# Expert stage: the eight single tiles placed between the pairs instead of at the end, with a ring of five row buffers

## What was changed

The tiles stay the same: 32 pairs and 8 singles. The loop now goes over turns of ten tiles, of which the fifth and the tenth are singles, so that after every four pairs stands one single; the first turn is unrolled, three turns are in the loop, and only the last two slots of the pipeline stand behind it. The ring of row buffers (and of their metadata) grows from four to five. `halves`, `granules` (how many halves stand ahead of a tile) and the entry in the table are worked out from the place in the turn. The expert's number is loaded in every step, where the singles had theirs loaded ahead of the stage.

```diff
--- before.py
+++ after.py
@@ -60,9 +60,10 @@
             if number is None or lag <= number < n + lag:
                 back = -((u - lag) // turn)
                 f(i - back if back else i, (u - lag) % turn)
-    for k in range(4):
+    head = max(4, turn)
+    for k in range(head):
         slot(k // turn, k % turn, k)
-    with eng.Fori(4 // turn, alike // turn) as i:
+    with eng.Fori(head // turn, alike // turn) as i:
         for u in range(turn):
             slot(i, u)
     for k in range(alike // turn * turn, n + lags):
@@ -88,8 +89,12 @@
     CAP = T + P
     ROW = C + 16
     COMB, TOK = C, C + E
-    assert PAIRS % 4 == 0
-    RING = 4
+    RING = 5
+    TURN = 2 * RING
+    SINGLE = (RING - 1, TURN - 1)
+    EACH = 2 * TURN - len(SINGLE)
+    FIRST = [2 * u - sum(x < u for x in SINGLE) for u in range(TURN)]
+    assert PAIRS % 8 == 0 and PAIRS // 8 * len(SINGLE) == SINGLES
     VW = D + 1
     NHC = HB * VW
     PIECE = HC * C
@@ -257,23 +262,26 @@
         def last_group(i, u):
             return isinstance(i, int) and 2 * i + u == NG - 1
 
-        def halves(j):
-
-            return 1 if isinstance(j, int) and j >= PAIRS else 2
-
-        def granules(j):
-
-            return PAIRS + j if isinstance(j, int) and j >= PAIRS else 2 * j
-
-        held = {}
-
-        def expert_of(eng, name, j):
-
-            if not (isinstance(j, int) and j >= PAIRS):
-                return eng.value_load(tile_exp[0:1, dyn(j)], min_val=0, max_val=E - 1)
-            if (name, j) not in held:
-                held[name, j] = eng.value_load(tile_exp[0:1, dyn(j)], min_val=0, max_val=E - 1)
-            return held[name, j]
+
+        def halves(u):
+
+            return 1 if u % TURN in SINGLE else 2
+
+        def granules(i, u, back=0):
+
+            turns, at = divmod(u - back, TURN)
+            return EACH * i + (EACH * turns + FIRST[at])
+
+        def entry(i, u):
+
+            pairs = PAIRS // (NT // TURN)
+            if u in SINGLE:
+                return len(SINGLE) * i + (PAIRS + SINGLE.index(u))
+            return pairs * i + (u - sum(x < u for x in SINGLE))
+
+        def expert_of(eng, i, u):
+
+            return eng.value_load(tile_exp[0:1, dyn(entry(i, u))], min_val=0, max_val=E - 1)
 
         block = ctx.enter_context(nc.Block())
 
@@ -378,22 +386,22 @@
                 sp.wait_ge(scattered[u], 16 * GT * NG)
 
             def load_rows(i, u):
-                j = RING * i + u
+                j = TURN * i + u
                 if early(i, 1) and u == 2:
 
                     sp.wait_ge(wlo, 2 * NG)
                     for k in range(2):
                         sp.wait_ge(x2_out[k], 8 * NG)
                     sp.dma_start(b2_sb[:].rearrange("p e c -> p (e c)"), b2.partition_broadcast(P)).then_inc(b2_in, 16)
-                r = sp.value_load(tile_row[0:1, dyn(j)], min_val=0, max_val=E * CAP)
-                if not early(i, 1):
+                r = sp.value_load(tile_row[0:1, dyn(entry(i, u))], min_val=0, max_val=E * CAP)
+                if not early(j, RING):
 
                     sp.wait_ge(meta_done, 2 * (j - RING + 1))
-                H = halves(j)
-                sp.dma_start(rin[:, u, 0:H].rearrange("p h r -> p (h r)"),
-                             scratch[dyn(r, H * P)].rearrange("(p h) r -> p (h r)", p=P)).then_inc(rows_in[u], 16)
-
-            staged(sp, NT, [(load_rows, 0)], turn=RING, alike=PAIRS)
+                H = halves(u)
+                sp.dma_start(rin[:, u % RING, 0:H].rearrange("p h r -> p (h r)"),
+                             scratch[dyn(r, H * P)].rearrange("(p h) r -> p (h r)", p=P)).then_inc(rows_in[u % RING], 16)
+
+            staged(sp, NT, [(load_rows, 0)], turn=TURN)
 
 
         @block.gpsimd
@@ -445,21 +453,21 @@
                 pool.wait_ge(x2_out[u], 8 * NG)
 
             def add_rows(i, u):
-                j = RING * i + u
-                for h in range(halves(j)):
-                    n = granules(j) + h
+                j = TURN * i + u
+                for h in range(halves(u)):
+                    n = granules(i, u) + h
                     pool.wait_ge(y_done, n + 1)
 
                     if h == 0 and not early(j, 1):
                         pool.wait_ge(added, 16 * n)
                     pool.sem_inc(pool_go, 1)
                     g.indirect_dma_start(
-                        out=out, out_offset=bass.IndirectOffsetOnAxis(ap=meta[:, u, h, E:E + 1], axis=0),
+                        out=out, out_offset=bass.IndirectOffsetOnAxis(ap=meta[:, u % RING, h, E:E + 1], axis=0),
                         in_=y[:, u % 2, h], in_offset=None, bounds_check=T - 1, oob_is_err=False,
                         compute_op=ALU.add).then_inc(added, 16)
 
-            staged(pool, NT, [(add_rows, 0)], turn=RING, alike=PAIRS)
-            pool.wait_ge(added, 16 * granules(NT))
+            staged(pool, NT, [(add_rows, 0)], turn=TURN)
+            pool.wait_ge(added, 16 * granules(NT // TURN, 0))
 
 
         @block.scalar
@@ -561,8 +569,8 @@
 
 
             def hi_part(i, u):
-                j = RING * i + u
-                W = halves(j) * P
+                j = TURN * i + u
+                W = halves(u) * P
                 for k in range(4):
                     act.wait_ge(hx_done, 4 * j + k + 1)
                     if k == 0 and not early(j, 2):
@@ -580,40 +588,39 @@
                              ACT.Copy).then_inc(zin_sb, 1)
 
             def split_hi(i, u):
-                j = RING * i + u
-                H = halves(j)
-                act.wait_ge(rows_in[u], 16 * (i + 1))
+                j = TURN * i + u
+                H = halves(u)
+                act.wait_ge(rows_in[u % RING], 16 * (2 * i + u // RING + 1))
                 if not early(j, 2):
                     act.wait_ge(zin_psum, j - 1)
-                a.activation(zsplit[:, u % 2, 0:H, 0:C], rin[:, u, 0:H, 0:C].bitcast(F32), ACT.Copy).then_inc(zhi, 1)
+                a.activation(zsplit[:, u % 2, 0:H, 0:C], rin[:, u % RING, 0:H, 0:C].bitcast(F32), ACT.Copy).then_inc(zhi, 1)
 
             def meta_copy(i, u):
 
-                j = RING * i + u
-                H = halves(j)
-                act.wait_ge(rows_in[u], 16 * (i + 1))
-                if not early(i, 1):
-                    act.wait_ge(added, 16 * granules(j - RING + 1))
-                a.activation(meta[:, u, 0:H, E:E + 1], rin[:, u, 0:H, TOK:TOK + 1], ACT.Copy).then_inc(meta_done, 1)
-                a.activation(meta[:, u, 0:H, 0:E].bitcast(F32), rin[:, u, 0:H, COMB:COMB + E].bitcast(F32),
+                j = TURN * i + u
+                H = halves(u)
+                r = u % RING
+                act.wait_ge(rows_in[r], 16 * (2 * i + u // RING + 1))
+                if not early(j, RING):
+                    act.wait_ge(added, 16 * granules(i, u, RING - 1))
+                a.activation(meta[:, r, 0:H, E:E + 1], rin[:, r, 0:H, TOK:TOK + 1], ACT.Copy).then_inc(meta_done, 1)
+                a.activation(meta[:, r, 0:H, 0:E].bitcast(F32), rin[:, r, 0:H, COMB:COMB + E].bitcast(F32),
                              ACT.Copy).then_inc(meta_done, 1)
 
             def weigh(i, u):
-                j = RING * i + u
-                e = expert_of(act, "act", j)
+                j = TURN * i + u
+                e = expert_of(act, i, u)
                 act.wait_ge(meta_done, 2 * (j + 1))
                 if not early(j, 2):
-                    act.wait_ge(added, 16 * granules(j - 1))
-                for h in range(halves(j)):
-                    act.wait_ge(yv_done, granules(j) + h + 1)
+                    act.wait_ge(added, 16 * granules(i, u, 1))
+                for h in range(halves(u)):
+                    act.wait_ge(yv_done, granules(i, u) + h + 1)
                     a.activation(y[:, u % 2, h], yv[:, h], ACT.Copy,
-                                 scale=meta[:, u, h].bitcast(F32)[:, dyn(e)]).then_inc(y_done, 1)
+                                 scale=meta[:, u % RING, h].bitcast(F32)[:, dyn(e)]).then_inc(y_done, 1)
 
             act.wait_ge(tables, 1)
             act.wait_ge(num_psum, GT * NG)
-            for j in range(PAIRS, NT):
-                expert_of(act, "act", j)
-            staged(act, NT, [(split_hi, 0), (hi_part, 1), (zin_copy, 0), (meta_copy, 0), (weigh, 2)], turn=RING, alike=PAIRS)
+            staged(act, NT, [(split_hi, 0), (hi_part, 1), (zin_copy, 0), (meta_copy, 0), (weigh, 2)], turn=TURN)
 
 
         @block.vector
@@ -1003,12 +1010,13 @@
 
 
             def y_part(i, u, h, e):
-                j = RING * i + u
-                n = granules(j) + h
+                j = TURN * i + u
+                n = granules(i, u) + h
                 if h == 0:
                     dve.wait_ge(l2_psum, j + 1)
                 if not early(j, 1):
-                    dve.wait_ge(y_done, granules(j - 1) + h + 1)
+                    last = halves(u - 1)
+                    dve.wait_ge(y_done, granules(i, u, 1) + min(h + 1, last))
```

(50 more changed lines are left out.)

## What the kernel has to compute

```python
def _L0_ffn_ref(x, gate_w, w1, b1, w2, b2):
    NUM_EXPERTS = 8
    HIDDEN = 1024
    TOP_K = 2
    B, S, D = x.shape
    xf = x.reshape(-1, D)
    T = xf.shape[0]
    gate_logits = xf @ gate_w.T
    gate_probs = jax.nn.softmax(gate_logits, axis=-1)
    topk_scores, topk_idx = jax.lax.top_k(gate_probs, TOP_K)
    topk_scores = topk_scores / jnp.sum(topk_scores, axis=-1, keepdims=True)
    combine = jnp.zeros((T, NUM_EXPERTS), dtype=x.dtype)
    combine = combine.at[jnp.arange(T)[:, None], topk_idx].set(topk_scores)
    h = jax.nn.relu(jnp.einsum('td,ehd->teh', xf, w1) + b1)
    expert_out = jnp.einsum('teh,edh->ted', h, w2) + b2
    out = jnp.einsum('ted,te->td', expert_out, combine)
    return out.reshape(B, S, D)
x = x + _L0_attn_ref(_layernorm(x, axis=-1), ...)
x = x + _L0_ffn_ref(_layernorm(x, axis=-1), ...)
```

## The kernel as it stood

| | us |
|---|---|
| time, median of 3 runs | 700.61 (700.53 to 702.54) |
| the profiled execution | 703.39 |
| its span | 701.6 |
| TensorE busy (matmul) | 602.2 (86%) |
| TensorE weight loads busy | 437.6 (62%) |
| VectorE busy | 515.8 (74%) |
| ScalarE busy | 315.2 (45%) |
| GpSimd busy | 218.1 (31%) |
| layer 1 matmuls (L1233) busy | 206.0 |
| layer 2 matmuls (L1249 and L1251) busy | 173.7 + 115.2 |

### One profiled run, no edit

One profiled execution on the slowest core, in us unless ns is written; L12 is line 12 of the kernel. 1 busy time (PEld: TensorE's weight loads), 2 busy tenths in 40 slices (PEclk: granted clock), 3 DMA queues, 4 the chain that ended last, 5 costly groups with the idle time before them and its releaser, 6 DMA issues.

```text
span 701.6 us, 15779 instructions
## 1 busy us (share of the span) xinstructions
PE 602.2 (86%) x4213; PEld 437.6 (62%) x4214; DVE 515.8 (74%) x1340; ACT 315.2 (45%) x579; POOL 218.1 (31%) x180
## 2 busy tenths in 40 slices
PE   6999999583857532899999999999999999998993
PEld 4545445473746420677777777777777777776772
DVE  6999999788597863567776776767767777676662
ACT  1565545461644420344444444444445444444441
POOL 1333344007365544013133232331322313223212
PEclk9999999855555555899999999999999999999998
DMA  8333321768486425223232332233323322123100
GB/s 285 123 121 125 146 99 81 268 228 285 161 270 243 177 73 190 93 35 57 50 47 50 49 55 47 42 54 53 46 47 46 54 52 38 31 42 43 23 6 2
DMA packets 30277, 69.08 MB, mean 98 GB/s; under 512 B 5408, under 2 KB 16672, under 8 KB 28064
## 3 DMA queue, kind: packets, MB, share of 16 engines
q1 hardware_dynamic: 16800, 51.31, 22.1%
q0 software_dynamic: 13440, 17.32, 14.1%
HBM read 41.53 MB, written 28.13 MB: 99 GB/s over the span
## 4 chain that ended last, share of the span: by engine, by line
PE 58%; issue 3%; POOL 3%; DVE 3%; DMA 3%; ACT 1%; DVEq 0%; SPq 0%; POOLq 0%; ACTq 0%
PE ps L1233 27%; PE ps L1249 17%; PE ps L1251 9%; POOL rows_by_expert L438 3%; PE ps L1263 2%; DMA rows_by_expert<-rows,idx 1%; PE ps L1186 1%; DMA out<-y,meta 1%; PE ps L1105 1%; PE ps L1175 1%; DMA rin<-rows_by_expert 0%; ACT zin L578 0%; DVE yv L1015 0%; DVE yu L1012 0%; DVE hx L1027 0%
## 5 line engine op out<-in xcount | busy, mean ns | idle before, releaser
L1233 PE MATMUL ps<-zin,w_split 128*128 128x256 f16 (+1 forms) x1920 | 206.0, 265 | 4.0 <-ACT zin L578 3.9
L456 POOL DMA_INDIRECT out<-y,meta x72 | 112.2, 1558 | 310.7 <-ACT y L609 300.9
L1233 PEld LDWEIGHTS ps<-zin,w_split 128*128 x1920 | 176.8, 98 | 28.8 <-issue 5.0
L1249 PE MATMUL ps<-w_split,hhi 128*128 x576 | 173.7, 379 | 1.8 <-DVE yv L1015 1.3
L570 ACT ACTIVATE hhi<-hx 128x512 f16<-128x512 f32 (+1 forms) x160 | 93.4, 588 | 125.9 <-DVE hx L1027 125.1
L1027 DVE SCALAR_TENSOR_TENSOR hx<-ps,l_scale,b_scaled 128x512 f32<-128x512 f32 (+1 forms) x160 | 107.7, 692 | 18.7 <-issue 9.3
L1251 PE MATMUL ps<-w_split,hlo 128*128 x576 | 115.2, 273 | 0.0
L1034 DVE SCALAR_TENSOR_TENSOR hlo<-hx,hhi 128x512 f16<-128x512 f32 (+1 forms) x160 | 101.4, 634 | 6.7
L1251 PEld LDWEIGHTS ps<-w_split,hlo 128*128 128x128 f16 x576 | 56.3, 98 | 61.0
L438 POOL DMA_INDIRECT rows_by_expert<-rows,idx x64 | 65.5, 1024 | 85.6 <-DVE idx L928 67.9
L609 ACT ACTIVATE y<-yv,meta 128x256 f32<-128x256 f32 x72 | 36.5, 508 | 96.4 <-DVE yv L1015 92.9
(11 more groups left out here) (157 smaller groups left out, 684.6 us busy)
## 6 DMA issues: line engine op xcount, KB each, us to landing
w_stage<-w SPq DMA_DIRECT2D x16, 1024.0 KB, 4.9
rin<-rows_by_expert SPq DMA_DIRECT2D x32, 272.0 KB, 2.7
x_ring<-x SPq DMA_DIRECT2D x16, 512.0 KB, 5.7
q_transposed<-qt_ring SPq DMA_DIRECT2D x8, 512.0 KB, 2.7
qt_ring<-q_transposed SPq DMA_DIRECT2D x8, 512.0 KB, 6.2
out<-x SPq DMA_DIRECT2D x8, 512.0 KB, 7.2
out<-y,meta POOLq DMA_INDIRECT x72, 3.8
rows_by_expert<-pad_rows SPq DMA_DIRECT2D x8, 136.0 KB, 1.8
```

Source lines behind the costliest of these rows:

```text
L456: g.indirect_dma_start(out=out, out_offset=bass.IndirectOffsetOnAxis(ap=meta[:, u, h, E:E + 1], axis=0), in_=y[:, u % 2, h], in_offset=Non ...
L1233: ins = t.matmul(ps[:, k, h * TS:h * TS + W], w, zin[:, u % 2, zz, 0:W], start=(n == 0), stop=(n == 3 * CC - 1))
L1249: t.matmul(ps[:, 4 + h], hhi[:, u % 2, c, h * P:(h + 1) * P], both, start=(c == 0), stop=False)
```

## Forecast, written ahead of the run

TensorE was taken to bound the expert stage, with a VectorE and ScalarE chain as floor around singles. Slots +15.6 us (399.0 to 414.6) and about +3 at the end gave 719; predicted 718 us, 8 times in 10 between 708 and 724.

## Measured

The edit cost 5.4% of the run time.

The changed kernel takes 739.32 us (median of 4 runs, 738.56 to 741.16); the kernel before takes 701.58 us (4 runs). The ratio is 1.0541, with a 95% interval of 1.0517 to 1.0565: 37.7 us slower. The profiled execution took 738.56 us, its span is 736.8 us, 35.2 us longer than that of before.

What follows compares the result with a forecast made beforehand.

Steps and rivals of the forecast that it cites:

- A single between pairs does not shorten its slots: Expert stage: 7 slots with a single's layer 1 at 10.2 us, 7 with its layer 2 at 10.4.
- the sum: First to last layer 1, 39 slots: 399.0 us before, 414.6 after, so +15.6; about +3 more at the end.
- What sets those slots: Slots around a single: VectorE's split ends 4.26 us after the start, ScalarE's zin copy 10.25, whatever TensorE needs.
- The other slots keep their length: Remaining slots of the expert stage: 17 counted at 10.89 us and 8 at 10.66, lengths also used for before.
- The end, about +3: End of the kernel: about +3 us, as a pair's layer 2 and adds stand before the last single.
- The rival, that a single costs only its columns and the kernel ends at 694: Inserted singles: VectorE's chain gives way, each costs some 5.9 us instead of 6.8; kernel 694 us; faster given 0.08.

## Review

### Why the prediction had the direction and the mechanism right, and the size wrong

The forecast was 718 us (708 to 724), slower, by 17; the time rose by 38, to 739.3.

**A single between pairs does not shorten its slots: right.** The forecast put the slot with a single's layer 1 at 10.2 us and the next, with its layer 2, at 10.4. In the changed kernel they measure 10.29 to 10.59 and 10.13 to 10.63, where the loop does not jump. With the changed kernel's loop written out, so that nothing jumps, it takes 416.7 us from the first layer 1 to the last (279.75 to 696.41), and the kernel before 399.3 (281.75 to 681.08): +17.3 where the sum had +15.6, and 1.7 of that is one layer at the lower clock. With the loop written out in both orders, singles between pairs took 723.5 us and singles last 705.3: the placement alone costs 18.2 us, the largest part of the loss. That this is near the sum's 18.6 is in part luck: the sum counted from the kernel before, and the order with the singles last is 3.7 us slower than that here, as each of its steps loads the expert's number.

**What sets those slots: right.** The forecast named two floors. In the slot with a single's layer 1 the transposes wait for VectorE's split of the rows, which ends about 4.2 us after the slot's start. In the next slot the chain on VectorE and ScalarE ends with ScalarE's copy of the next tile's transposed rows, about 10.25 us after the start. The changed kernel waits for that copy after each of seven singles, 14.1 us in all. With the copy moved ahead of the last two hidden parts, the slot after a single fell from about 10.4 to 8.29 us (the forecast had said that TensorE needs about 8.6) and the kernel to 717.1 us. The slot with the single's layer 1 stayed at 10.37 us, with a wait of 1.18 us for the split ahead of its transposes.

**The other slots keep their length: wrong, and this is the step that failed.** The sum gave every remaining slot the length of before; it had no term for the loop and none for the clock. The profiled execution is 35.2 us longer where the sum had 18.6. Of the 16.6 us between them the jumps back in the loop are 6.1, layers at the lower clock 6.7, the end of the kernel 2.1 and slightly longer slots 2.2, less 0.5 for an earlier start.

First, the loop. Its body grew from four slots to ten, and each jump back costs: TensorE stood 1.8 and 1.6 us and VectorE twice 2.5 us waiting for nothing but their next instruction, and the two slots around each of the two jumps lost 3.0 us. Writing out the loop of the changed kernel took 15.8 us away (739.3 to 723.5), and writing it out with the singles last took 10.2 away (715.6 to 705.3). The loop of four slots had no such loss: its slots are all 10.88 or 10.89 us, across seven turns. The instruction queues fit that the code has to be fetched anew. From 380 to 618 us, where both kernels are in their loop, the kernel before moved no packet on them; the changed kernel moved 23 on one and 13 on the other, and seven of these came within 14 us around a jump, where the kernel without the loop had two. Fetching alone costs nothing that can be seen: the kernel without the loop moved 19 and 11 packets in the same stretch, and from 310 to 700 us its TensorE and VectorE never waited more than 0.4 us for an instruction alone. That the jump waits for the fetch is an inference from this; no run changed the length of the body alone. The Trainium skill, "Advanced Engine Details and Errata", section "ISA Cache", says that an engine holds its instructions in two lines of 16 KB, on TensorE in 128 KB in all; the trace agrees on the size of a packet of the first queue (0.72 MB / 44 is about 16 KB), and a body too long for that store would explain that only the long loop pays. The same page of the Trainium skill, section "Control Flow Timing", gives about 108 ns to a compare-and-branch; the 3.0 us measured for each jump are far more than the branch.

Second, idle TensorE cost clock. In four of the slots that follow the wait for the copied rows, the granted clock was 0.50 for a part of layer 1 (1.2 in place of 2.4 GHz), and the layer took 7.08 us in place of 5.40: 6.7 us together. With the waits taken away no layer 1 of a pair between singles took 7.08 us any more. With the loop written out the waits were 1.67 or 1.68 us instead of 1.95 to 2.18 in all cases but the last (2.02), and only that one was followed by the lower clock. The Trainium skill, "TensorE: Matmul & The Clock Gate", section "The HAM clock gate", says that there are only these two levels; the stretches inside the drop show 0.50, and those around it 1.00. The forecast took no price for the clock, although the second pair of the stage already showed the pattern before the change: 2.17 us of waiting, then 7.08 us of layer 1.

**The end, about +3: too small.** The forecast gave the end of the kernel 3 us more, as a pair's layer 2 now stands before the last single. From the start of the last layer 1 to the end it takes 25.66 us in place of 20.52, so +5.1. The last single's layer 2 waits 2.24 us for the result of the pair ahead of it, and its add to the output is issued 18.7 us after the start of the last layer 1 (729.84 less 711.14), where it was 13.5 before (694.58 less 681.08).

**The rival, that a single costs only its columns and the kernel ends at 694:** it did not happen, as the slots show. A slot of a single came down to about 5.9 us only where singles stand next to each other, and only with ScalarE's copy moved forward.

The main cause of the 38 us is thus the placement, with its floor under two slots for each single: 18.2 us, measured with the loop written out in both orders. The second is the loop over ten slots, 15.8 us, of which 6.1 are the two jumps themselves, 5.0 the lower clock in three more slots and 2.0 the longer waits behind singles. The rest, 3.7 us, is the difference between the kernel before (701.6) and the kernel with singles last and no loop (705.3). It goes away when the expert's numbers of the singles are loaded ahead of the stage: that kernel takes 699.7 us. How much these loads cost where a single stands between pairs was not measured. With the singles last, the loop's one jump cost 8.0 us, 5.6 of standstill and 2.4 of lower clock, where each jump here cost 3.0; why it stood so much longer stays open.

### What to carry to other kernels

In a software pipeline a short item shortens its slots only if every engine's chain in them gets shorter. Here a short item between long ones paid its long neighbours' floor on both sides, and the short items were best kept together. Sum each engine's chain to the copy that releases the next slot, not only the engine that looks busy: a copy that sits behind unrelated steps of the same engine can be that floor, and moving it was worth 22 us here (7 of them clock) and 6 us in the kernel before. A longer loop body is not free either: compare the slots at the jump back with those inside, and the waits inside the loop with those in slots that are written out.

### What the runs showed of the hardware that was not expected

- A jump back to the start of a loop of ten slots cost 3.0 us twice in one kernel and 8.0 us once in another, with TensorE idle for 1.6 to 5.4 us; in a loop of four slots it cost nothing that shows. That loop moved no packet on the instruction queues from 380 to 618 us, the loop of ten moved 36.
- The granted clock fell after some short idle times only. Of fourteen waits for the copied rows behind singles (seven in the changed kernel, seven with its loop written out), seven of 1.67 or 1.68 us and two of 1.96 and 2.17 us were followed by a layer of its usual length (5.4 us), and five of 1.95 to 2.18 us were followed by a layer of 7.08 us. The length of the wait alone does not decide: 1.95 us was followed by a drop, and 2.17 us once was and once was not.
- Engine order hid a wait: the singles at the end of the kernel before hung on a copy that ended 0.14 to 0.78 us before their layer 1, yet the profile showed one wait of 0.44 us for it in all these slots. Moving the copy shortened the slots of singles from 6.8 to about 5.9 us.
- Loading one number into a register in each step on three engines cost 0.6 us in each slot of singles, where the loads ahead of the stage were compared with it; in the slots of pairs every kernel loads in the step, so that they show nothing on it.
